# Routing of tokens in eight groups of tiles instead of six, with evenly paced stores

## The edit

The groups become seven of four tiles and one of three. The tables follow, with `rooms` and `place` in one step of the loop. The stores of the first six groups, tiles 0 to 23, wait until the tile eight behind has been evicted (or the last one); before, groups 0, 1 and 2 waited for the tile 10, 9 and 8 behind, and group 3 (tiles 20 to 23) only for its positions. Two small buffers move into the room of another that is free by then.

```diff
--- before.py
+++ after.py
@@ -36,22 +36,22 @@
     YW = D + E
     NF = FC * YW
     TR = NS * P
-    GROUPS = ((0, 8), (8, 16), (16, 20), (20, 24), (24, 28), (28, NS))
+    GROUPS = ((0, 4), (4, 8), (8, 12), (12, 16), (16, 20), (20, 24), (24, 28), (28, NS))
     NGR = len(GROUPS)
     FIRST = ((0, 4), (4, 8), (8, NT))
     NFG = len(FIRST)
     RANK0, COUNT0 = 256, 448
     W2_PARTS = ((0, 2), (2, 6), (6, 11), (11, E))
     RC = 6 * E
-    PACE = (10, 9, 8)
-
-
-    CHOOSE_AT = {12: 0, 20: 1, 24: 2, 27: 3}
-    WEIGH_AT = {13: 0, 21: 1, 25: 2, 28: 3}
-    ROOMS_AT = {14: 0, 22: 1, 26: 2, 28: 3}
-    PLACE_AT = {15: 0, 23: 1, 26: 2, 28: 3}
-    TANH_AT = {11: 0, 19: 1, 23: 2, 27: 3, 30: 4}
-    RANKS_AT = {12: 0, 20: 1, 25: 2, 28: 3, 31: 4}
+    PACE, PACED = 8, 6
+
+
+    CHOOSE_AT = {8: 0, 12: 1, 16: 2, 20: 3, 24: 4, 27: 5}
+    WEIGH_AT = {9: 0, 13: 1, 17: 2, 21: 3, 25: 4, 28: 5}
+    ROOMS_AT = {10: 0, 14: 1, 18: 2, 22: 3, 26: 4, 28: 5}
+    PLACE_AT = {10: 0, 14: 1, 18: 2, 22: 3, 26: 4, 28: 5}
+    TANH_AT = {7: 0, 11: 1, 15: 2, 19: 3, 23: 4, 27: 5, 30: 6}
+    RANKS_AT = {8: 0, 12: 1, 16: 2, 20: 3, 24: 4, 28: 5, 31: 6}
     LAG = 3
     H_BANKS = (2, 3, 0)
     TAGS_AT = (2, 9)
@@ -204,8 +204,6 @@
         added = sb("added", [P, E])
         shift = sb("shift", [P, 2, E])
         hot_sum = sb("hot_sum", [P, NGR, E], BF16)
-        trash = sb("trash", [P, NS])
-        posf = sb("posf", [P, NR])
         dist = sb("dist", [P, S])
         after = sb("after", [P, P])
         rev = sb("rev", [P, E])
@@ -217,6 +215,8 @@
         rw0 = sb("rw0", [P, E + 1])
         wraw = sb("wraw", [P, 4, D])
         wT = sb("wT", [P, 4, D])
+        trash = wT[:, 0, 0:NS]
+        posf = wT[:, 1, 0:NR]
         bd = sb("bd", [P, 1])
         oscale = sb("oscale", [P, 1])
         stat = sb("stat", [P, 3, NT])
@@ -768,8 +768,8 @@
                 for g in range(NGR):
                     pool.wait_ge(pos_ready, NFG + l * NGR + g + 1)
                     for t in range(*GROUPS[g]):
-                        if g < len(PACE):
-                            pool.wait_ge(y_ev, l * NS + min(NS, t + PACE[g]))
+                        if g < PACED:
+                            pool.wait_ge(y_ev, l * NS + min(NS, t + PACE))
                         pool.indirect_dma_start(xs_dram[l + 1][:, :], bass.IndirectOffsetOnAxis(ap=pos[:, t:t + 1], axis=0),
                                                 xrow[:, t, 0:XW], None).then_inc(y_put, 16)
             for t in range(NS):
```

## The program it belongs to

```python
def _unipool_layer(xt, router, W1, W2):
    logits = xt @ router
    probs = jax.nn.softmax(logits, axis=-1)
    w = jnp.max(probs, axis=-1)
    idx = jnp.argmax(probs, axis=-1)

    def body(acc, params):
        w1, w2, i = params
        h = jax.nn.silu(xt @ w1) @ w2
        sel = jnp.where(idx == i, w, 0.0)
        return (acc + sel[:, None] * h, None)
    out, _ = jax.lax.scan(body, jnp.zeros_like(xt), (W1, W2, jnp.arange(W1.shape[0])))
    return out
```

## The kernel as it stood

| | |
|---|---|
| time, median of 3 runs | 626.38 us (625.01 to 630.03) |
| the profiled execution's own time | 627.02 us |
| its span | 625.3 us |
| PE busy | 571.6 us (91%) |
| DVE busy | 458.4 us (73%) |
| ACT busy | 427.6 us (68%) |
| POOL busy | 369.4 us (59%) |
| L773, indirect stores between layers | x93, 90.4 us busy |

### Its profile

One profiled execution on the slowest core, in us unless ns is written; L12 is line 12 of the kernel. 1 busy time (PEld: TensorE's weight loads), 2 busy tenths in 40 slices (PEclk: granted clock), 3 DMA queues, 4 the chain that ended last, 5 costly groups with the idle time before them and its releaser, 6 DMA issues.

```text
span 625.3 us, 14509 instructions
## 1 busy us (share of the span) xinstructions
PE 571.6 (91%) x4722; PEld 491.7 (79%) x4722; DVE 458.4 (73%) x1367; ACT 427.6 (68%) x1033; POOL 369.4 (59%) x395
## 2 busy tenths in 40 slices
PE   7999999899999999989999799998976977799996
PEld 6889999589994999949998467966744755587886
DVE  8644558856677556876311889899999999998946
ACT  3375667556675467645677389899888898896442
POOL 5563057701475025743547413686999999998964
PEclk9899999999999999979999999978879899899988
DMA  8966742155421663125321200000000000000002
GB/s 282 325 227 94 191 75 60 52 61 163 85 58 49 92 152 64 56 52 73 77 54 47 71 1 1 1 2 2 0 1 2 0 2 1 1 2 2 2 3 68
DMA packets 104123, 39.86 MB, mean 64 GB/s; under 512 B 85906, under 2 KB 96178, under 8 KB 103922
## 3 DMA queue, kind: packets, MB, share of 16 engines
q1 hardware_dynamic: 98018, 29.34, 20.8%
q0 software_dynamic: 4480, 9.30, 4.4%
q10 hardware_dynamic: 1552, 0.30, 0.2%
HBM read 20.32 MB, written 18.59 MB: 62 GB/s over the span
## 4 chain that ended last, share of the span: by engine, by line
PE 52%; DVE 27%; issue 8%; ACT 7%; DMA 2%; POOL 2%; SPq 1%; DVEq 0%; POOLq 0%; ACTq 0%
PE PS L2394 18%; PE PS L2379 17%; DVE W2s L1433 3%; ACT W1s L1992 2%; DVE PS L1557 2%; DVE PS L1549 2%; DVE W1s L1585 2%; PE PS L2294 2%; DVE PS L1552 2%; DVE W1s L1578 2%; PE PS L2761 1%; PE PS L2591 1%; PE PS L2646 1%; PE PS L2778 1%; DMA sorted_x<-xrow,pos 1%
## 5 line engine op out<-in xcount | busy, mean ns | idle before, releaser
L773 POOL DMA_INDIRECT sorted_x<-xrow,pos x93 | 90.4, 972 | 129.9 <-DVE pos L1248 101.6
L2379 PE MATMUL PS<-wide,swt 128*128 128x128 f32 x992 | 131.8, 277 | 2.1 <-DVE wide L1313 1.1
L2379 PEld LDWEIGHTS PS<-wide,swt 128*128 128x128 f32 x992 | 120.8, 192 | 3.7 <-DVE swt L1307 1.9
L2394 PE MATMUL PS<-W2s,wide 128*128 x672 | 94.7, 284 | 0.0
L2394 PEld LDWEIGHTS PS<-W2s,wide 128*128 128x128 f32 x672 | 85.8, 191 | 0.1
L1780 ACT ACTIVATE xrow<-PS,tags 128x144 f32<-128x144 f32 (+1 forms) x124 | 46.9, 378 | 44.2 <-PE PS L2394 42.8
L1774 ACT ACTIVATE wide<-PS 128x512 f32<-128x512 f32 x84 | 49.6, 590 | 24.4 <-PE PS L2379 22.9
L891 POOL TENSOR_TENSOR W1s<-W1s,xrow 128x1024 f32<-128x1024 f32 x21 | 49.9, 2379 | 8.2 <-DVE W1s L1580 7.0
L1992 ACT ACTIVATE W1s<-W1s,ab 128x128 f32<-128x128 f32 x168 | 51.3, 396 | 4.8 <-DVE W1s L1580 4.5
L1316 DVE STREAM_TRANSPOSE wide<-wide 128x128 f32<-128x128 f32 x116 | 33.6, 301 | 27.8 <-DMA wide<-sorted_x 26.9
L778 POOL DMA_INDIRECT results<-xrow,pos x31 | 31.0, 999 | 36.2 <-ACT xrow L1780 24.9
(11 more groups left out here) (437 smaller groups left out, 1379.4 us busy)
## 6 DMA issues: line engine op xcount, KB each, us to landing
wide<-sorted_x SPq DMA_DIRECT2D x224, 32.0 KB
sorted_x<-wide SPq DMA_DIRECT2D x9, 520.0 KB, 3.1
W1s<-in_L_ffn_W_dram SPq DMA_DIRECT2D x1, 4096.0 KB
sorted_x<-wide SPq DMA_DIRECT2D x1, 2015.0 KB, 11.6
sorted_x<-xrow,pos POOLq DMA_INDIRECT x109, 5.6
sorted_x<-wide SPq DMA_DIRECT2D x3, 455.0 KB, 3.6
xres<-in_L_attn_x_dram SPq DMA_DIRECT2D x4, 256.0 KB, 4.8
xrow<-results SPq DMA_DIRECT2D x4, 256.0 KB, 3.9
```

What stands on the lines that cost most here:

```text
L773: pool.indirect_dma_start(xs_dram[l + 1][:, :], bass.IndirectOffsetOnAxis(ap=pos[:, t:t + 1], axis=0), xrow[:, t, 0:XW], None).then_inc(y_ ...
L2379: m = pe.matmul(PS[:, bank, f * P:(f + 1) * P], w1st[:, (c - 1) % WB, f * P:(f + 1) * P], xring[:, (c - 1) % R, :], start=True, stop=True)
L2394: m = pe.matmul(PS[:, 4 + t % 2, 0:w], hTs[t % LAG][:, f * P:(f + 1) * P], W2s[:, f * YW:f * YW + (E - 1) * NF + w][:, bass.ds(w2, w)], st ...
```

## On the chip

Run time went up by 0.63%.

| | before | after |
|---|---|---|
| median | 626.55 us (38 runs, 624.58 to 631.81) | 630.45 us (38 runs, 628.01 to 634.47) |
| ratio, 95% interval | | 1.0063 (1.0049 to 1.0076), so slower by 0.63%, some 3.9 us |
| profiled execution, time and span | 627.02 us, 625.3 us | 630.04 us, 628.3 us |
| DVE busy in the span | 458.4 us | 484.1 us |

A forecast was written before the change was run, and what follows sets the result against it. TensorE was taken to set the pace in the loops, and GpSimd's last stores the path between layers. 2 x 1.2 + 0.6 = 3.0 us, less 0.3 us for rank products, gave 2.7 us: 629.0 us, range 624.8 to 632.8 us.

The forecast's parts named there:

- The step on the last stores: At each change of layer, tile 23 waits for tile 30's eviction, so GpSimd's last stores start 1.2 us later.
- The sum of 3.0 us for the three gaps: Changes of layer: 1.2 us for each of the first two, 0.6 us for the third, where stores have some slack.
- VectorE's load: In a layer loop VectorE comes to some 50 us, under TensorE; new stalls at most a few tenths of a microsecond.
- The gain of 0.3 us from cheaper rank products: In the layer loops, cheaper rank products on TensorE take 0.3 us off the forecast sum.

## Review

### Why the prediction was right, and which step of it failed

**The outcome and its main cause.** In what follows a loop is the time from the first to the last eviction of a layer, and a gap is the time from there to the first eviction of the next layer. The kernel went from 626.55 to 630.45 us, ratio 1.0063 (1.0049 to 1.0076). The forecast was 629.0 us with a range of 624.8 to 632.8 us, slower but within 1%, and that held. The cause has two parts of nearly equal size, and the forecast had one of them. Part one is the new wait: tiles 20 to 23 may be stored only when tiles 27 to 30 have been evicted, which lengthens the three gaps between layers by 2.97 us in sum (57.85 to 60.82 us). Part two is that VectorE falls behind in the middle of each loop and lets TensorE wait, which lengthens the three loops by 2.35 us in sum (170.63 to 172.98 us). With the wait alone added to the kernel before, the time was 630.20 us and only the gaps grew, to 60.80 us. With the wait removed and three weight copies moved off VectorE in the changed kernel, although it still routes in eight groups, it took 627.47 us, ratio to before 1.0006 (0.9984 to 1.0029), and loops and gaps were those of before within 0.5 us each in sum. The split rests on these stages and not on the totals: with only the wait removed the median was 629.55 us, with only the copies moved 630.64 us.

**The step on the last stores was right.** It said that the store of tile 23, held until the last eviction, would move past it, that GpSimd would then work off its queue at 1.27 us a tile without a pause, and that tile 24 and the last group would start 1.2 us later. Measured from the last eviction, tile 24 moved from 0.38 to 1.80 us behind it and the last store from 8.02 to 9.43 us behind it: 1.4 us. The 0.2 us more come from one tile earlier: the store of tile 22 already waited for the eviction of tile 29 and started 0.27 us behind it, so GpSimd reached tile 23 0.53 us after the last eviction. The chain of waits changed as the step implies, from VectorE's routing to nine stores in a row on GpSimd. The sum of 3.0 us for the three gaps (1.2, 1.2 and 0.6) met the 2.97 us measured, though not gap by gap: the means of two profiles each are +1.8, +0.8 and +0.3 us, so that the sum is so close is partly luck. In the first gap the last store and the load that follows it in the chain of waits took 4.57 and 5.07 us with the change and 4.49 and 4.43 us before, which is 0.1 to 0.6 us on top of the 1.4 us. In the second gap the last store landed 3.1 us after its start in both profiles of before and 2.3 and 2.6 us after it with the change, which gave 0.5 to 0.8 us back. In the third, TensorE's attention products hide most of the delay, as was said: the loads began 11.85 instead of 10.53 us behind the last eviction, but these products ended only 15.5 us behind it (15.1 us before). A change of 0.3 us is no more than this gap moves between two profiles of one kernel (0.2 and 0.5 us).

**The step that failed was VectorE's load.** It said that a loop would hold some 50 us of VectorE's work, still under TensorE's, and that no more than a few tenths of a microsecond of new stalls would come of it. The work itself was less than that (46.19 us in the second loop, from 38.30 us before), and yet the loops got 2.35 us longer. The mean over a loop hid the crowding. From the eviction of tile 13 to that of tile 18 in the second loop VectorE was busy 5.63 of 9.82 us before and 9.71 of 11.25 us after. In those steps it has both the routing of a group and the copies of the first weights of tiles 16 to 19, which in the steps around them are ScalarE's. The old schedule routed nothing in steps 16 to 19, between its group of tiles 0 to 7 and that of 8 to 15; the new one routes tiles 8 to 11 there, and the table that says who copies was not changed with it. The copy for tile 19 was queued behind 2.9 us of routing and TensorE waited 0.60 us for it. The queue took up the slack, but the stall of that size needed two things more: a pause of 0.48 us before the copy and a copy of 0.60 instead of 0.43 us. Without both it would have ended at 166.12 us, just before TensorE was free at 166.22 us; that is an estimate from the lines of the timeline. With the copies for tiles 17 to 19 on ScalarE the three loops took 56.92, 56.84 and 56.82 us, against 56.80, 56.81 and 56.81 us before.

A group of four does not cost VectorE half of a group of eight. The subtraction of the maximum took 0.301 us for eight tiles and 0.225 us for four, the reciprocal 0.953 and 0.553 us. Drawn as straight lines, both pairs leave about 0.15 us at no elements at all; this is an estimate. The Trainium skill, in VectorE: DVE Perf Modes, section The TRN2 errata — SBUF-src ops pay a fixed extra latency per instruction, says that operations of VectorE that read from SBUF run slower than specified by a fixed time per instruction, not by a factor; the first pair agrees in that twice the elements cost a third more, and how much of the fixed part lies beyond the specification no run here shows.

**The gain of 0.3 us from cheaper rank products did not come.** The forecast took it off although it had said that these products cost about as much as before, and that earlier statement is the right one. Each of the four smaller sets of rank products stretched the loop by about 0.2 to 0.25 us where it stood, the two large ones before by 0.40 and 0.46 us. With the three copies moved and the stalls gone the three loops were 0.16 us longer than in the first profile of before, so the products are worth next to nothing in either direction.

**Two errors met.** The forecast was 3.0 us in the gaps, -0.3 us in the loops and nothing elsewhere, 2.7 us in all; measured were 2.97 us, 2.35 us and, by difference, -1.4 us, 3.9 us in all. It missed the loops and still came within 1.5 us of the time, because the total grew by less than the four layers did. That is luck. What follows the four layers has the same code in both kernels, and took 284.9 and 286.7 us in the two profiles of before, 282.7 and 283.7 us in those of after. In these profiles some of the loss is given back there. In that part the granted clock of TensorE changes level many times, in another pattern in each profile (over the first 20 us its mean was 1.00 and 0.83 in the two profiles of before, 1.00 and 0.91 in those of after), but no run held it fixed, so why the later part is shorter stays open. The times of single changes can't be added here: moving the copies alone took 1.9 us out of the four layers and nothing out of the median, and with the wait removed as well the same move took 2.1 us out of it (629.55 to 627.47 us).

### What to carry to other kernels

When work is cut into smaller and more frequent pieces, look at the engine that does it in the steps where it already has something else to do, not at its mean over the loop; the tables that share out the other work belong to the same change. A wait that paces work must be free before the moment at which that engine becomes the last link: with tiles 0 to 19 paced and the copies moved the kernel took 627.47 us, not to be told from before, and four paced tiles more delayed the last stores by 1.4 us in each change of layer. And where two causes of some 2 us stand in a time that scatters by more than that between executions, measure the stages in the trace: loops of one kernel agreed within 0.35 us between its two profiles, while the totals of these two executions were 3.0 and 3.6 us apart.

### What the runs showed of the hardware that I had not expected

- An engine with a fifth of its time free can still stall another: VectorE was busy for 46.19 of 58.20 us in the loop in which TensorE waited for it the longest.
- The copy of the first weights, whose source address is loaded into a register just before, often started late on VectorE. In the four layers of the changed kernel the profile counts 24 pauses before this copy, 5.1 us in all and up to 0.5 us each, for which it shows no wait; before there were 13, 3.1 us in all. Such a pause of 0.48 us was part of the stall at tile 19. Whether the register is the reason was not tried.
- A gap between layers can change what it hangs on without any change of the kernel. In the second gap before, the chain ran through the last stores in one profile (granted clock 1.00) and through TensorE's attention products in the other (0.91, their last set 1.07 us later behind the last eviction), and the gap was 19.09 and 19.13 us.
- GpSimd's store usually started 0.27 to 0.28 us after the end of the eviction that it waited for (113.19 to 113.47 us is one case). The first store of a group, which first waits for the positions too, took longer although these had long been ready: the eviction of tile 27 ended at 110.82 us and the store of tile 20 started at 111.58 us, 0.76 us later. In the first loop it happened at each of the six paced groups (0.75 to 0.80 us behind the eviction; at one of them the positions came 0.15 us after the eviction) and cost nothing here; its reason was not tried.
